# A graph layer and its mixture of experts: the expert layer done chunk by chunk between the edge columns

## The chip, the cores and the metric
The kernel runs on one core of one Trainium2 chip. The metric is the device time of one execution in microseconds (us); lower is better.

## The reference
`reference` is one message-passing layer and one mixture-of-experts layer over N = 6250 nodes of 256 features, with 106,250 edges sorted by their target node, all in float32:

```python
h = _layernorm(x) @ W_eff.T                      # W_eff: W with small entries pruned by a column norm
msg = edge_weight[:, None] * h[src]
norm_feat_msg = jnp.linalg.norm(msg, axis=1)
mask0 = (norm_feat_msg < THR_A * norm_all_msg) & ~lock      # lock: locked target, or src == dst
out = jax.ops.segment_sum(jnp.where(mask0[:, None], 0.0, msg), dst, num_segments=n) + b
x = x + out
xn = _layernorm(_layernorm(x)) * gamma + beta
top_vals, top_idx = jax.lax.top_k(xn @ Wr + br, 2)          # 2 of 8 experts for each node
y = sum over e of (gelu(xn @ W1[e] + b1[e]) @ W2[e] + b2[e]) * w_full[..., e]    # 256 -> 512 -> 256
x = x + y
```

## The kernel before, in words
P = 128 nodes are a *window*; 49 windows cover the nodes, and 7 windows (896 nodes) are a *chunk*, so there are 7 chunks. 128 edges are a *tile*; there are 831. The program is a row of blocks, each of which ends with all engines meeting.

1. **Preparation** (lines 189 to 724). The edge lists are turned into columns; nodes are normed; `h` and its row norms are computed and written to the DRAM tensor `h_rows`; a histogram of edge sources on PE (L599, operands made on DVE at L502, L505 and L509) gives the threshold. POOL meanwhile works out a table: for each chunk 132 *columns*, each a pair (edge tile, window of the chunk), since a tile can touch two windows. The table also says whether the tiles lie near a straight line (within `REACH`); if not, more rounds are made. The rows here show 833 gathers, one round.
2. **Edge columns** (L813 to L992), in the text the scatter stage. POOL gathers the `h` rows of each tile by an indirect DMA (L864) into a ring `G` of 40 slots, in *lots* of 8 tiles; before a lot it waits until the columns that used these slots are done. Per lot DVE computes the edge coefficients (L948 to L955). Per column ACT makes the kept weights by lock (`keepw`, L891), DVE the weighted one-hot matrix `S` (L984), and PE adds `S` times the gathered rows into four PSUM banks (L920). After the 132 columns of a chunk DVE adds the sums to `acc`, which holds all nodes in SBUF (L990), and PE clears the banks (L912). `S` and `keepw` are rings of 12. Every engine runs its columns in the same order, the first six chunks in a hardware loop.
3. **Routing** (L1059 to L1305), by chunks of 7 windows: bias and statistics on DVE, norm on ACT (L1232), transposes and router matmuls on PE (L1259, L1268), choice of two experts on DVE, positions by a running count on PE (L1276, L1281), and 14 indirect DMAs on POOL that write the normed rows to the slots of their experts in DRAM (L1300).
4. **Expert tiles** (L1308 to L1470). 106 tiles of 128 rows, sorted by expert: SP loads the rows (L1371) and W1 of the tile's expert, 512 KB (L1374); PE transposes (L1440), multiplies by W1 (L1450), ACT applies gelu (L1398), PE multiplies by W2 (L1459), DVE adds b2 (L1424), ACT's queue stores the tile.
5. **Combining** (L1473 to L1534). POOL gathers each node's two expert outputs (98 indirect DMAs, L1516), DVE adds them, weighted, to `acc` (L1495), SP stores the result.

## Time and profile before

| what | value |
|---|---|
| median of 3 executions | 2100.94 us (2100.84 to 2103.9) |
| the profiled execution: its own time | 2100.84 us |
| its span | 2099.1 us |
| TensorE clock granted, mean of the span | 0.773 |
| busy: PE, DVE, ACT, POOL | 63%, 43%, 31%, 50% |
| DMA traffic | 251.41 MB, mean 120 GB/s |

The span is what the profiler saw of one execution; 1.7 us of its own time lie around it. A granted clock of 1.0 is 2.4 GHz and of 0.5 is 1.2 GHz; a value between is a mixture over the stretch. A row of a group of instructions gives a line of the program, an engine and an operation, the tensor written and the ones read, how many there were, their busy time and the mean length of one in ns, and behind the bar how long the engine had been idle before them and which engine and line ended most of that ("issue": nothing that the profile shows). A row of the timeline gives start and length in us and, in brackets, the idle time before it. On PE a float32 matmul is recorded as two.

### The profile page before, as it was taken

What the parts mean: (1) busy time and instruction counts of PE and PEld (TensorE: products, weight loads), DVE (VectorE), ACT (ScalarE), POOL (GpSimd) and SP (SyncE); (2) the same over time, 40 slices, a digit from 0 to 9 for tenths busy, and PEclk for the clock granted to TensorE, in tenths of its full rate; (3) what the DMA queues carried; (4) which work ended last, traced back from release to release, by engine and by line L of the source; (5) the groups of instructions that cost most, each with busy time, mean ns of one, the idle gap of its engine ahead of it and who ended that gap; (6) DMA issues with size and microseconds to landing.
All of it is one profiled execution on the core that took longest, in us unless ns stands there. A gap on an engine that the chain in (4) does not pass through costs nothing. (4 is left out here: it accounts for less than half of the span.)

```text
span 2099.1 us, 32248 instructions
## 1 busy us (share of the span) xinstructions
PE 1324.2 (63%) x6237; PEld 1086.1 (52%) x6238; DVE 911.3 (43%) x2699; ACT 647.2 (31%) x1728; POOL 1059.2 (50%) x1155
## 2 busy tenths in 40 slices
PE   2689936656566565565565555566439999999300
PEld 2568724444444444444444443456339999999200
DVE  7988824343443443443434443365512222222223
ACT  0745213333333333333333333333213333333000
POOL 2810067767767767767767767617720000000476
PEclk6779857777767867777778778765569999999655
DMA  4021143333333333333333333332246666666354
GB/s 152 0 80 53 53 116 106 106 94 106 106 90 105 106 91 105 106 91 105 106 91 105 105 86 106 99 108 97 99 157 200 218 207 208 207 209 209 113 153 138
DMA packets 138490, 251.41 MB, mean 120 GB/s; under 512 B 23015, under 2 KB 78047, under 8 KB 138112
## 3 DMA queue, kind: packets, MB, share of 16 engines
q0 software_dynamic: 49392, 135.37, 23.4%
q1 hardware_dynamic: 73712, 101.04, 14.8%
q10 hardware_dynamic: 15264, 13.90, 1.9%
q14 instruction: 109, 0.89, 0.1%
q8 instruction: 13, 0.21, 0.0%
HBM read 208.49 MB, written 41.72 MB: 119 GB/s over the span
## 5 line engine op out<-in xcount | busy, mean ns | idle before, releaser
L864 POOL DMA_INDIRECT big<-h_rows,scratch x833 | 792.7, 952 | 301.3 <-issue 233.8
L920 PE MATMUL ps<-big 128*128 x1848 | 639.8, 518 | 435.2 <-DVE big L984 435.2
L920 PEld LDWEIGHTS ps<-big 128*128 128x128 f32 x1848 | 478.3, 267 | 600.2 <-issue 503.7
L891 ACT ACTIVATE big<-scratch,coef 128x128 f32 x924 | 376.2, 481 | 758.0 <-DVE coef L955 673.7
L984 DVE SCALAR_TENSOR_TENSOR big<-nodes,coef,big 128x128 f32<-128x128 f32 x924 | 316.7, 353 | 241.6 <-ACT big L891 186.2
L1513 POOL TENSOR_TENSOR gate<-ones 128x1 f32<-128x1 f32 x7 | 1.4, 202 | 419.9 <-DVE pos_now L1482 419.8
L1450 PE MATMUL ps<-xTt,big 128*128 128x128 f32 x1696 | 208.6, 276 | 0.0
L1398 ACT ACTIVATE hidT<-ps,param_cols 128x128 f32<-128x128 f32 x424 | 120.8, 368 | 274.1 <-PE ps L1450 240.8
L1459 PE MATMUL ps<-big,hidT 128*128 x848 | 200.5, 379 | 0.8 <-ACT hidT L1398 0.8
L1450 PEld LDWEIGHTS ps<-xTt,big 128*128 128x128 f32 x1696 | 199.0, 193 | 0.9
L948 DVE COPY coef<-scratch 128x8 f32 (+1 forms) x105 | 20.2, 192 | 370.1 <-SPq L846 370.1
L1459 PEld LDWEIGHTS ps<-big,hidT 128*128 128x128 f32 x848 | 153.1, 190 | 17.5 <-issue 1.0
L1424 DVE TENSOR_TENSOR yrow<-ps,b_b 128x256 f32<-128x256 f32 x106 | 45.0, 425 | 261.0 <-PE ps L1459 258.4
L599 PE MATMUL ps<-partA,big 128*128 128x147 bf16 x832 | 121.1, 314 | 35.3 <-DVE partA L509 35.2
L599 PEld LDWEIGHTS ps<-partA,big 128*128 128x128 bf16 x832 | 97.2, 120 | 55.7 <-DVE partA L509 40.9
L1300 POOL DMA_INDIRECT slot_inputs<-scratch,pos_slot x98 | 102.0, 1041 | 28.8 <-issue 28.8
L1516 POOL DMA_INDIRECT big<-slot_outputs,pos_now x98 | 96.8, 988 | 29.2 <-issue 29.2
L1417 DVE TENSOR_SCALAR xTt<-ps,param_cols 128x128 f32<-128x128 f32 x212 | 76.5, 403 | 61.9 <-PE ps L1440 37.2
L1495 DVE SCALAR_TENSOR_TENSOR acc<-big,weight_k,acc 128x256 f32 (+1 forms) x98 | 40.1, 480 | 89.1 <-DMA big<-slot_outputs,pos_now 89.1
L856 POOL MEMSET big<- 128x256 f32 x1 | 0.3, 316 | 152.2 <-POOLq L401 152.2
L509 DVE TENSOR_TENSOR partA<-oneA,w_parts 128x2352 bf16<-128x2352 bf16 x52 | 72.7, 1398 | 0.0
L1440 PE MATMUL ps<-ident,xrow 128*128 128x128 f32 x212 | 41.5, 278 | 49.2 <-DMA xrow<-slot_inputs 48.2
(292 smaller groups left out, 959.2 us busy)
## 6 DMA issues: line engine op xcount, KB each, us to landing
big<-in_L_ffn_W_dram SPq DMA_DIRECT2D x106, 512.0 KB, 3.8
xrow<-slot_inputs SPq DMA_DIRECT2D x106, 128.0 KB, 3.5
slot_outputs<-yrow ACTq DMA_DIRECT2D x106, 128.0 KB, 2.2
big<-h_rows,scratch POOLq DMA_INDIRECT x833, 2.8
h_rows<-scratch SPq DMA_DIRECT2D x7, 899.5 KB, 4.9
acc<-in_x_dram SPq DMA_DIRECT2D x4, 1536.0 KB
out_dram<-acc SPq DMA_DIRECT2D x6, 896.0 KB
big<-in_L_ffn_W_dram SPq DMA_DIRECT2D x1, 4096.0 KB, 17.4
```

The source lines that it names most:

```text
L509: dve.tensor_tensor(partA[:, s], oneA[:, s].unsqueeze(2).to_broadcast(all_parts), w_parts[:, bass.ds(quad, QUADS)].unsqueeze(3).to_broadca ...
L599: last = pe.matmul(ps[:, 5, 0:3 * WINDOWS], oneB[:, s, t // INNER, :, t % INNER], partA[:, s, t // INNER, :, :, t % INNER].rearrange("p a ...
L864: nc.gpsimd.indirect_dma_start(G[:, u % RING, :], None, h_dram, bass.IndirectOffsetOnAxis(ap=src_rows[:, c * PER + u, 0:1], axis=0)).then_ ...
L891: act.activation(keepw[:, k % KEEP, :], lockrow[:, bass.ds((wide + win) * P, P)], ACT.Identity, scale=coef[:, 1, bass.ds(slot, 1)], bias=c ...
L920: pe.matmul(psf[:, bass.ds(win * D, D)], S[:, k % HOTS, :], G[:, bass.ds(slot, 1), 0:D].rearrange("p a d -> p (a d)"), start=False, stop=F ...
L984: dve.scalar_tensor_tensor(S[:, k % HOTS, :], nodes[:, bass.ds(win * P, P)], coef[:, 2, bass.ds(slot, 1)], keepw[:, k % KEEP, :], ALU.is_e ...
L1300: nc.gpsimd.indirect_dma_start(xs_dram, bass.IndirectOffsetOnAxis(ap=pos_slot[:, s, k, j:j + 1], axis=0), xg[:, s, j, :], None).then_inc(s ...
L1398: last = act.activation(hidT[:, s, k, :], ps[:, 2 + s, k * P:(k + 1) * P], ACT.Gelu, bias=b1T[:, bass.ds(expert * HC + k, 1)])
L1417: last = dve.tensor_scalar(xTt[:, u % 2, k, :], ps[:, u % 2, k * P:(k + 1) * P], gamma_col[:, k:k + 1], beta_col[:, k:k + 1], ALU.mult, AL ...
L1450: last = pe.matmul(ps[:, 2 + u % 2, h * P:(h + 1) * P], w1_now[:, u % XS, k, h * P:(h + 1) * P], xTt[:, u % 2, k, :], start=(k == 0), stop ...
L1459: last = pe.matmul(ps[:, 6 + u % 2, 0:D], hidT[:, u % 2, k, :], w2_sb[:, bass.ds(expert * (HC * D) + k * D, D)], start=(k == 0), stop=(k = ...
L1516: nc.gpsimd.indirect_dma_start(y_got[:, s, k, j, :], None, ys_dram, bass.IndirectOffsetOnAxis(ap=pos_now[:, s, k, j:j + 1], axis=0)).then_ ...
```

## The change
Stages 2 to 5 become one block. A single count `g` of columns runs from 0 to `END` on every engine, and each engine issues, beside column `g`, what is due there of the expert layer of earlier chunks. Counted from the end of a chunk's own columns: its eviction at once, statistics at 3, norm on ACT from 10, transposes and router matmuls on PE window by window from 12 and 14 (one window every two columns), choice at 33, count at 35, positions at 38, and from 54 on one expert tile every `PACE` = 5 columns: the turn at that column, the product with W1 six columns on, that with W2 twelve columns on, DVE's and ACT's part of each step 4 columns (`LATE`) behind PE's. The outputs of a chunk are combined 88 and 112 columns into the chunk after the next. The last chunk has no columns after it; its steps follow each other in the same order.

Experts are sorted within a chunk, so each chunk has its own tiles: at most 2 x 7 + 8 = 22, 154 in all instead of 106. W1 is loaded for each.

POOL's queue now holds, between its lots of gathers, the 14 scatters of a chunk (behind the lot that has tile 56 of the next chunk) and the output gathers of a chunk, 7 and 7 (behind the lots with tiles 72 and 94 of the chunk after the next); the last chunk's scatters and the last two chunks' output gathers follow the last lot. The gathers number 831 and not 833, and chunks share lots. The rings of `S` and `keepw` have 11 slots instead of 12, `REACH` is 7 instead of 8, PSUM banks of the expert tiles are single and not double.

`acc` gives its room to W2, b2, the rows of three tiles and the gathered outputs. So the nodes go to DRAM (`rows`, 6.4 MB, one DMA) ahead of the columns, and each chunk is loaded into one of two slots `xc` before its eviction, written back behind it and loaded again (`xo`) to be combined. The bias `b` is added in preparation, on POOL, 7 operations of 128 x 1792. The lock row of a chunk is loaded when needed, and no longer as a whole.

The handling of irregular edge lists is another one: general loops over pairs of tiles (`gen_...`) stand ahead of the columns, with weight 0 and one turn where the table is regular: in that one turn two gathers, a chunk's lock row, DVE's coefficients, two 128 x 896 weight rows and two 128 x 896 one-hot rows, 14 matmuls and an eviction. POOL's first lot waits for its end (`gen_done`). The edge list here is regular in both: the columns lie at most 6.7 tiles off the line.

Core of the diff (the bodies of the moved steps, which keep their operations, are left out):

```diff
-COLS = 132
 PACK = 12
-REACH = 8
+REACH = 7
...
-    CHUNKS = GROUPS
-    PER = -(-TILES // CHUNKS)
-    RCOLS = CHUNKS * PER + CHUNKS
+    SIZES = [GROUP] * GROUPS
+    EACH = round(E / N)
+    WIDTHS = [(EACH + 1) * n + 6 for n in SIZES]
+    COLS = max(WIDTHS)
+    LOTS = -(-TILES // LOT)
...
+    EXPECTED = [STARTS[c] * EACH + k * EACH / (EACH + 1) for c in range(CHUNKS) for k in range(WIDTHS[c])]
+    DUE = [min([g for g in range(TOTAL) if EXPECTED[g] + REACH >= LOT * q]) for q in range(LOTS)]
...
+    MOE_AT, PACE = 54, 5
+    HID_AT, OUT_AT, LATE = PACE + 1, 2 * PACE + 2, 4
+    MTILES = [2 * n + EXPERTS for n in SIZES]
+    FIRST = [sum(MTILES[:c]) for c in range(CHUNKS + 1)]
+    CHUNK_OF = [c for c in range(CHUNKS) for _ in range(MTILES[c])]
+    TURN_AT = [COL0[c + 1] + MOE_AT + PACE * (n - FIRST[c]) for n, c in enumerate(CHUNK_OF)]
+    COMBINE_AT = [COL0[c + 2] + 88 if c + 2 <= CHUNKS else TOTAL + COLS + 88 for c in range(CHUNKS)]
+    END = COMBINE_AT[CHUNKS - 1] + 60
...
+                    pool.wait_ge(bias_in, 16)
+                    pool.wait_ge(colsq_ready, KC * GROUPS)
+                    pool.wait_ge(xn_ready_dve, (GROUP - ACT_NORMS) * GROUPS)
+                    for k in range(GROUPS):
+                        at = acc[:, k * GROUP:(k + 1) * GROUP, :]
+                        g.tensor_tensor(at, at, bias_b[:, :].unsqueeze(1).to_broadcast([P, GROUP, D]), ALU.add)
...
+            STATS_AT, STD_AT, SCALE_AT, NORM_AT, XTURN_AT, XKEEP_AT, ROUTE_AT = 3, 6, 8, 10, 12, 13, 14
+            TOP_AT, COUNT_AT, PLACE_AT, EXP_AT, SOFT_AT = 33, 35, 38, 42, 46
...
+                    for g in range(END):
+                        for c in chunks_at(g, 1):
+                            sp.wait_ge(evicted, c + 1)
+                            sp.dma_start(rows_of(c), xc[:, c % 2, 0:SIZES[c], :]).then_inc(xc_out, 16)
+                        for c in chunks_at(g, 26):
+                            if c + 2 < CHUNKS:
+                                lock_row(c + 2)
+                                sp.wait_ge(normed, STARTS[c + 1])
+                                sp.wait_ge(xc_out, 16 * (c + 1))
...
+                        for n in tiles_at(g, -8):
+                            c = CHUNK_OF[n]
+                            if n == FIRST[c]:
+                                sp.wait_ge(sent, 32 * STARTS[c + 1])
+                            if n >= XS:
+                                sp.wait_ge(turned4, n - XS + 1)
+                            row = (n - FIRST[c]) * P
+                            sp.dma_start(xrow[:, n % XS, :], xs_dram[c % 2][row:row + P, :]).then_inc(x_in4[n % XS], 16)
+                            expert = expert_of(sp, n, experts)
+                            if n >= XS:
+                                sp.wait_ge(hid_up, n - XS + 1)
+                            sp.dma_start(w1_now[:, n % XS].rearrange("p c (a h) -> p c a h", a=1),
+                                         W1.rearrange("e (c k) h -> k c e h", k=P)[:, :, bass.ds(expert, 1), :]
+                                         ).then_inc(w1_in[n % XS], 16)
...
+                    pool.wait_ge(gen_done, 1)
+
+                    def gather_lot(q):
+                        if q >= RING // LOT:
+                            pool.wait_ge(added_up, columns_on(LOT * (q - RING // LOT) + LOT - 1))
+                        for t in range(LOT * q, min(LOT * q + LOT, TILES)):
+                            nc.gpsimd.indirect_dma_start(
+                                G[:, t % RING, :], None, h_dram,
+                                bass.IndirectOffsetOnAxis(ap=src_rows[:, t, 0:1], axis=0)
+                            ).then_inc(gathered[q % (RING // LOT)], 16)
...
+                    def scatter(c):
+                        pool.wait_ge(rows_ready, c + 1)
...
+                        for j in range(SIZES[c]):
+                            for k in range(2):
+                                nc.gpsimd.indirect_dma_start(
+                                    xs_dram[c % 2],
+                                    bass.IndirectOffsetOnAxis(ap=pos_slot[:, k, j:j + 1], axis=0),
+                                    xg[:, j, :], None).then_inc(sent, 16)
...
+                    def gather_outputs(c, part):
+                        if part == 0:
+                            for s in range(2):
+                                pool.wait_ge(y_out[s], 16 * (FIRST[c + 1] // 2))
+                        for j in range(SIZES[c]):
+                            used = 2 * STARTS[c] + part * SIZES[c] + j - SIZES[c if part else c - 1] + 1
+                            if part or c:
+                                pool.wait_ge(added, used)
+                            nc.gpsimd.indirect_dma_start(
+                                y_got[:, j, :], None, ys_dram[c],
+                                bass.IndirectOffsetOnAxis(ap=pos_got[:, c, part, j:j + 1], axis=0)).then_inc(got[j], 16)
+
+                    for q in range(LOTS):
+                        gather_lot(q)
+                        for c in range(CHUNKS - 1):
+                            if q == (STARTS[c + 1] * EACH + 56) // LOT:
+                                scatter(c)
+                        for c in range(CHUNKS - 2):
+                            for part in range(2):
+                                if q == (STARTS[c + 2] * EACH + 72 + 22 * part) // LOT:
+                                    gather_outputs(c, part)
+                    scatter(CHUNKS - 1)
+                    for c in range(CHUNKS - 2, CHUNKS):
+                        for part in range(2):
+                            gather_outputs(c, part)
...
+                    for g in range(END):
+                        if g < TOTAL:
+                            add_up(g)
+                        for c in range(CHUNKS):
+                            for j in range(SIZES[c]):
+                                if g == COL0[c + 1] + ROUTE_AT + 2 * j:
+                                    route(c, j)
+                                if g == COL0[c + 1] + XTURN_AT + 2 * j:
+                                    turn_rows(c, j)
+                        for c in chunks_at(g, COUNT_AT):
+                            count(c)
+                        for n in tiles_at(g, 0):
+                            turn_tile(n)
+                        for n in tiles_at(g, HID_AT):
+                            into_hidden(n)
+                        for n in tiles_at(g, OUT_AT):
+                            out_of_hidden(n)
...
+                    for g in range(END):
+                        if g < TOTAL:
+                            hots(g)
+                        for c in chunks_at(g + 1, 0):
+                            evict(c)
+                        for c in chunks_at(g, STATS_AT):
+                            stats(c)
+                        for c in chunks_at(g, SCALE_AT):
+                            scale(c)
+                        for c in chunks_at(g, TOP_AT):
+                            choose(c)
+                        for c in chunks_at(g, PLACE_AT):
+                            assign(c)
+                        for c in chunks_at(g, SOFT_AT):
+                            softmax(c)
+                        for n in tiles_at(g, LATE):
+                            keep_tile(n)
+                        for n in tiles_at(g, OUT_AT + LATE):
+                            finish(n)
+                        for c in range(CHUNKS):
+                            for part in range(2):
+                                if g == COMBINE_AT[c] + 24 * part:
+                                    combine(c, part)
```

The order of instructions on PE. Before, in the scatter stage, PE's queue holds columns alone (L920; `big` holds S and the gathered rows):

```order
L912 MATMUL ps<-blank 128x512 x4
L767 ISA
L767 TENSOR_LOAD tab
L919 ISA
L920 ISA
L920 MATMUL ps<-big 128x256
L919 REGISTER_ALU
```

With the change, in a stretch with expert tiles (L1165 is a column, L1205 the turn of a tile, L1216 its product with W1, L1229 the product of an earlier tile with W2):

```order
L1165 MATMUL ps<-big 128x256
L1205 MATMUL ps<-ident,acc 128x128 x2
L1165 ISA
L1165 MATMUL ps<-big 128x256
L1216 MATMUL ps<-xTt,big 128x128 x8
L1165 ISA
L1165 MATMUL ps<-big 128x256
L1229 ISA
L1229 MATMUL ps<-acc,hidT 128x256
```

The three steps of three different tiles stand behind three successive columns; then two columns follow with nothing between, and the pattern begins again.

On POOL, before, the scatter stage is gathers alone (a REGISTER_ALU row stands for the wait ahead of a lot); the scatters of stage 3 are in a block of their own:

```order
L864 DMA big<-h_rows,scratch 128x257 x8
L861 REGISTER_ALU
L864 DMA big<-h_rows,scratch 128x257 x7
```

With the change, from the end of the general loops on (`slot_inputs` are the expert inputs, `slot_outputs` the outputs, `acc` the room of the gathered outputs):

```order
L1005 DMA big<-h_rows,scratch 128x257 x176
L1017 DMA slot_inputs<-scratch,pos_slot 3072x256 x14
L1005 DMA big<-h_rows,scratch 128x257 x120
L1017 DMA slot_inputs<-scratch,pos_slot 3072x256 x14
L1005 DMA big<-h_rows,scratch 128x257 x16
L1030 DMA acc<-slot_outputs,pos_got 128x256 x7
L1005 DMA big<-h_rows,scratch 128x257 x24
L1030 DMA acc<-slot_outputs,pos_got 128x256 x7
L1005 DMA big<-h_rows,scratch 128x257 x80
```

From the second chunk's tiles on, 28 other indirect DMAs stand between the gathers of each chunk; at the end 42 follow the last gather.

## Rows read from the trace of the kernel before

**Rows 1.** The page, forty equal slices of the span: busy tenths and granted clock.
```profile
PE   2689936656566565565565555566439999999300
PEclk6779857777767867777778778765569999999655
```
**Rows 2.** The page, costliest groups: busy and mean, then idle before and its releaser.
```profile
L864 POOL DMA_INDIRECT big<-h_rows,scratch x833 | 792.7, 952 | 301.3 <-issue 233.8
L920 PE MATMUL ps<-big 128*128 x1848 | 639.8, 518 | 435.2 <-DVE big L984 435.2
...
L856 POOL MEMSET big<- 128x256 f32 x1 | 0.3, 316 | 152.2 <-POOLq L401 152.2
```
**Rows 3.** The gathers' line: minimum, median and maximum ns, first and last start, and waits.
```profile
L864 POOL DMA_INDIRECT big<-h_rows,scratch x833: 940/946/1249, 267.5 to 1358.8; - x167
...
  PE ps L920: 67.5, 71
```
**Rows 4.** The evictions' line, first and last start, and the timeline around one of them.
```profile
L990 DVE TENSOR_TENSOR acc<-acc,ps x7: 2020/2021/2022, 444.5 to 1378.2; 128x1792 f32 x7
...
758.74 2.02 DVE L990 TENSOR_TENSOR acc<-acc,ps 128x1792 f32 x1 [2.29 <-PE ps L920]
...
765.17 10.19 PE L920 MATMUL ps<-big 128*128 x33 [2.47 <-DVE big L984]
767.21 0.95 POOL L864 DMA_INDIRECT big<-h_rows,scratch  x1 [7.63 <-PE ps L920]
```
**Rows 5.** Three stretches: PE, PEld, DVE, ACT, POOL busy, then granted clock, DMA.
```profile
100.00:200.00 100.00, 86.96 (x535) 73.61 (x534) 83.54 (x122) 51.49 (x164) 11.72 (x20) 0.88 0.20 70
600.00:700.00 100.00, 61.62 (x179) 46.11 (x178) 41.37 (x141) 34.64 (x85) 69.84 (x74) 0.74 0.36 97
1600.00:1700.00 100.00, 99.83 (x691) 92.22 (x690) 28.13 (x79) 30.35 (x107) 0.00 (x0) 1.00 0.62 208
```
**Rows 6.** The last burst of columns on PE, and its microsecond in which the clock rises.
```profile
1366.03 12.07 PE L920 MATMUL ps<-big 128*128 x42 [3.47 <-DVE big L984]
...
1371.00:1372.00 1.00, 1.00 (x5) 0.70 0.00 0
```
**Rows 7.** Expert tiles on the timeline, and the line of their last step.
```profile
1553.74 0.69 PE L1440 MATMUL ps<-ident,xrow 128*128 128x128 f32 x2 [46.25 <-DMA xrow<-slot_inputs]
...
1945.58 0.38 PE L1440 MATMUL ps<-ident,xrow 128*128 128x128 f32 x2
...
1949.32 0.38 PE L1440 MATMUL ps<-ident,xrow 128*128 128x128 f32 x2
...
L1424 DVE TENSOR_TENSOR yrow<-ps,b_b x106: 424/425/426, 1565.1 to 1958.6; 128x256 f32<-128x256 f32 x106
```
**Rows 8.** The page: routing's scatters and the output gathers on POOL.
```profile
L1300 POOL DMA_INDIRECT slot_inputs<-scratch,pos_slot x98 | 102.0, 1041 | 28.8 <-issue 28.8
L1516 POOL DMA_INDIRECT big<-slot_outputs,pos_now x98 | 96.8, 988 | 29.2 <-issue 29.2
```
**Rows 9.** DVE and POOL early in the program, on the timeline.
```profile
45.57 0.20 POOL L426 TENSOR_TENSOR first<-ranges,first 7x7 f32<-7x7 f32 x1
...
48.27 0.45 POOL L432 TENSOR_TENSOR scratch<-scratch 7x132 f32<-7x132 f32 x1
...
60.31 1.48 DVE L505 TENSOR_TENSOR big<-big,bcol 128x2048 bf16<-128x2048 bf16 x1
...
119.22 1.22 DVE L505 TENSOR_TENSOR big<-big,bcol 128x2048 bf16<-128x2048 bf16 x1
```
**Rows 10.** The page, DMA issues: KB each and us to landing.
```profile
xrow<-slot_inputs SPq DMA_DIRECT2D x106, 128.0 KB, 3.5
...
big<-h_rows,scratch POOLq DMA_INDIRECT x833, 2.8
```
**Rows 11.** The program's end, on the timeline.
```profile
2091.30 2.86 DVE L1495 SCALAR_TENSOR_TENSOR acc<-big,weight_k,acc 128x256 f32<-128x256 f32 x7 [5.65 <-DMA big<-slot_outputs,pos_now]
2091.82 3.20 SPq L1533 DMA_DIRECT2D out_dram<-acc  x7
```

1326 lines of the change are left out of this document (613 added, 713 removed).

## Prediction
> **What bounds the kernel now.** I read the forty slices first. PE is half busy from slice 6 to slice 26, at a granted clock between its two levels, and full at the full clock only in slices 31 to 37, the expert tiles [rows 1]. So the program is a chain of stages with different limits, and the longest is the scatter stage: from the first gather at 267.5 to the end of the last eviction, 1378.2 + 2.0, it is 1113 of the 2099 us of span [rows 3, 4].
>
> What limits it is POOL. The groups give 833 gathers of 952 ns with 233.8 us of "issue" idle beside them: (792.7 + 233.8) / 833 = 1.23 us for each, whatever the other engines do [rows 2]. POOL waited for PE's columns only 67.5 us [rows 3], in the main at chunk ends, where DVE evicts, PE clears its banks and POOL finds its ring full: 7.63 us at the end of the third chunk [rows 4]. PE stood idle 435.2 us in this stage, waiting for S, which itself waits for gathered rows [rows 2]; DVE is 41% busy in it [rows 5]. From eviction to eviction a chunk takes (1378.2 - 444.5) / 6 = 155.6 us [rows 4].
>
> Everything behind it, 1380.2 to 2099.1, is 719 us in which POOL or PE mostly stands. That is what the change can put beside the columns. The question is what a chunk of columns costs once POOL, PE and DVE carry both.
>
> **Part by part, against the profiled execution** (span 2099.1; 1.7 us around it; its own 2100.84 is the median's value within 0.1).
>
> *Preparation.* POOL gets 7 bias additions of 128 x 1792. An addition on POOL takes 0.20 us for 7 elements and 0.45 for 132 [rows 9], 2.0 ns an element, so 3.8 us each and 27 us in all. POOL has 152.2 us free there [rows 2]; but DVE, which sets the pace of the histogram, lengthened its one-hot operation from 1.22 to 1.48 us where POOL's additions of 0.45 us ran beside it [rows 9], about half of POOL's time. I take half of 27, **14 us**; the bounds are 0 and 27. The Trainium skill, "SBUF — State Buffer", section "SBUF: two separate sides", says that VectorE and GpSimd hold a shared port pair for a whole instruction and the other fully blocks; by that rule the term would be 27 and the forecast 13 later.
>
> *The general pass before the first gather.* Nothing shows it, but its pieces have neighbours: two gathers and their landing, 2 x 1.25 + 2.8 [rows 2, 10], DVE's coefficients (1.2) and four operations of 896 columns (about 0.9 each), 14 matmuls at half clock of 0.89 (below), of which half run beside DVE, an eviction of 2.0 [rows 4]. That is 5.3 + 1.2 + 3.6 + 9 + 2 = 21 and semaphores between them: **24 us**, bounds 15 and 35. First gather at 267.5 + 14 + 24 = 305.5.
>
> *The nodes' way to DRAM and back.* 6.4 MB out, W2 in and two zero fills run beside chunk 0, on SP's queue. The gathers use the same DMA engines, which were 0.36 busy in this stage and carried 208 GB/s with the tiles [rows 5]. I add **5 us** (0 to 15) to the 177.0 us from first gather to first eviction [rows 3, 4]. Eviction of chunk 0 at 487.5. The later loads of W1 have 8 columns' time or more, about 11 us, against 3.5 to land [rows 10], and are costed at nothing; without that cover each would cost 3.5 us, 132 times.
>
> *POOL's queue per chunk.* The next chunk adds 14 scatters, every later one 14 scatters and 14 output gathers. They cost (102.0 + 28.8) / 98 = 1.33 and (96.8 + 29.2) / 98 = 1.29 us [rows 8]; less their slow first ones, 1.26. So 155.6 + 17.6 = 173.2 once, and 155.6 + 35.3 = **190.9** five times.
>
> *PE's queue per chunk.* The last burst of 21 columns lasts 12.07 us, the clock rising 5.6 us into it [rows 6]: a column is 0.44 us at full clock, 0.89 at half. A tile in steady state is 1949.32 - 1945.58 = 3.74 us at full clock [rows 7]. 132 x 0.44 + 22 x 3.74 = 58 + 82 = 140, routing about 12, the gap at the eviction 6.4 [rows 4]: 159 us at full clock, under POOL's 190.9. But POOL's scatters hold back the columns behind them, and with them PE's tiles, and in the stretch with tiles a lot costs PE 8.5 x 0.44 + 1.7 x 3.74 = 10.1 us against POOL's 9.9; so PE cannot get ahead, and it has lost time to regain at each chunk end. I keep the stall of the old chunk ends (it is inside the 155.6) and add **4 us** a chunk. DVE is busy 0.41 x 155.6 = 64 us of a chunk and ACT 54 [rows 5]; with the tiles and the routing both stay under 130 by my count: neither is near.
>
> *The sum up to the last eviction:* 487.5 + 177.2 + 5 x 194.9 = 1639.2.
>
> *The tail.* Behind the last eviction nothing covers the expert layer. Eviction, statistics and first norm take 9 us; seven windows go one after the other through PE, ACT and PE, with three tiles of the sixth chunk between them (11 us), together 24; choice, count and positions 10; 14 scatters of 1.33, 19 [rows 8]; landing and the load of the first tile 6. That is 68 us to the first turn. Then 22 tiles: 106 tiles took 1959.0 - 1553.7 = 405.3, that is 106 x 3.74 + 8.8 [rows 7], so 22 x 3.74 + 8.8 = 91. Store 3, 14 output gathers 17.5, landing 2.8 [rows 10], the last addition 0.5; the last store took from 2094.2 to 2099.1, 5 [rows 11]. Together **188 us**; bounds 170 and 215.
>
> 1639.2 + 188 + 1.7 = 1829, and I forecast **1830 us**, 271 less than now. Seen from the other side: 719 us of stages behind the columns become 188, and the columns become 38 + 5 + 22 + 5 x 39 = 260 us later. The 48 more tiles (180 us of PE) are paid only within POOL's time.
>
> **Rivals.**
>
> *PE sets the pace, at the clock it has now.* In the scatter stage today PE is 62% busy and gets 0.74; in preparation it is 87% busy and gets 0.88; only with tiles alone, 99.8% busy, 1.00 [rows 5]. If it stays at 0.76 in the mixed stage, PE's work per chunk is 152 / 0.76 = 200 + 6.4 + some 11 us of waiting behind POOL's scatters = 218. Six such chunks: 487.5 + 6 x 218 + 188 + 1.7 = 1985. For it speaks that waits of some us will stay in every chunk; against it that PE will be over 80% busy.
>
> *The change makes the kernel slower.* Its mechanism is the single order on PE. A tile's matmuls stand ahead of the next column, and the tile's DVE and ACT steps ahead of their columns, only 4 columns behind. With PE at half clock, 304 + 17 = 321 us a chunk, the time would be 2603. It decides from the point where 487.5 + 6p + 189.7 = 2099, that is p = 237 us a chunk, 42 more than forecast: a mean grant of 0.69 would bring it. The grant of 0.74 with PE idle a third of the time [rows 5] speaks against that. The Trainium skill, "TensorE: Matmul & The Clock Gate", section "HAM oscillation — how this bites in real kernels", says that gaps between bursts put the clock back to half and that this can recur in every turn of a loop; the rows show just that today, and the same page has it stay high where PE is kept fed.
>
> *The chunk ends close up.* POOL's inserted scatters let PE catch up, so that the ring never fills: the stalls go (6 x 8 = 48), the allowances too (24), and preparation is not longer (14): 1744. For it speaks that a lot now needs the ring 17.6 us later at one place in a chunk; against it that this place is not at the chunk end.
>
> *The change doesn't take its path:* the general pass would run in full. The edge list is at most 6.7 tiles off the line where 7 are allowed, so this is only a slip in the table: 1 in 100, and far slower.
>
> **How the numbers follow.** The forecast's own case, POOL's queue as the limit: 0.58, between 1785 and 1880. PE's clock: 0.22, of which 0.01 within 0.2% of now. Ends closed up: 0.13. Slower: 0.07, the slip included. The range takes the first case, the third and most of the way to the second: **1745 to 1960**; some 0.17 is outside. 0.2% of now is 4 us, about what a measurement of this kernel can tell from no change. So: faster 0.92, same 0.01, slower 0.07.
>
> **What would show it.** Right: the gathers start 38 us later; evictions about 195 us apart, the first interval shorter; POOL about 0.95 us busy of each 1.25 nearly without waits; PE over 80% busy at a grant near 0.9; 68 us between the last eviction and the next turn; 190 from it to the end. The forecast is wrong if POOL waits for PE's columns or for positions (`rows_ready`) over 15 us a chunk, if evictions are more than 210 us apart, or if the gathers' own step is above 1.3 us beside a busier DVE. Then the pace is set by PE's or DVE's order, not by POOL's queue.

## The result, and the profile after

The changed kernel takes **1962.7 us** (median of four runs, 1961.6 to 1964.0) against 2101.7 us beside it: 139 us less, a ratio of 0.934 with a 95% interval of 0.932 to 0.935. The forecast was 1830 and the range ended at 1960. The direction held; about half of the gain is missing. The profiled execution has a span of 1959.6 us.

The page of the changed kernel, its busy line, forty slices and a few groups (columns as before):

```profile
PE 1394.5 (71%) x7510; PEld 1188.1 (61%) x7517; DVE 931.6 (48%) x2874; ACT 730.1 (37%) x1984; POOL 1092.2 (56%) x1163
...
PE   2647972665639985778868877688857885889494
...
POOL 2871004777567646766476746775577747730412
PEclk7778975777579988889969988789989997989697
...
L1005 POOL DMA_INDIRECT big<-h_rows,scratch x831 | 795.8, 958 | 386.7 <-issue 239.5
...
L1356 DVE SCALAR_TENSOR_TENSOR big<-nodes,coef,big 128x128 f32<-128x128 f32 x924 | 305.1, 349 | 488.6 <-ACT big L1064 403.1
...
L1017 POOL DMA_INDIRECT slot_inputs<-scratch,pos_slot x98 | 96.4, 984 | 148.6 <-DVE pos_slot L1433 120.9
L1030 POOL DMA_INDIRECT acc<-slot_outputs,pos_got x98 | 98.5, 1005 | 132.6 <-DMA slot_outputs<-yrow 59.9
```

A gather still costs POOL (795.8 + 239.5) / 831 = 1.25 us, against 1.23 in [rows 2]. The two kinds of inserted transfers cost what they did. So the terms are right one by one, and yet POOL is far from busy: its digits go down to 4 or 5 once in every chunk, and PE's are not full either, at a granted clock that is mostly 0.8 or 0.9.

The seven evictions say where the time is. First the whole line of the eviction, then the two that bound the chunk looked at below (columns: min, median and max ns, first and last start):

```profile
L1364 DVE TENSOR_TENSOR scratch<-scratch,ps x7: 2021/2022/2023, 488.1 to 1772.8; 128x1792 f32<-128x1792 f32 x7
...
L1364 DVE TENSOR_TENSOR scratch<-scratch,ps x2: 2021/2022/2022, 1128.7 to 1346.6; 128x1792 f32<-128x1792 f32 x2
```

The first eviction stands at 488.1, where 487.5 was forecast. From the last to the end it is 1959.6 - 1772.8 = 186.8, where 188 was forecast. Between them lie six chunks of (1772.8 - 488.1) / 6 = 214 us (195, 226, 219, 218, 216 and 210), where 177 and five times 195 were forecast: 133 us more. The whole error is in the chunk.

What POOL waited for in one chunk, 1128.7 to 1346.6 (the view of the waits for POOL: total, times, longest), and where (the timeline: start, length, and in brackets the idle time before it):

```profile
POOL big L1005 <- issue: 34.4, 113, 0.3
POOL big L1005 <- PE ps L1165: 19.7, 6, 8.4
POOL slot_inputs L1017 <- DVE pos_slot L1433: 6.6, 1, 6.6
POOL big L1005 <- PE ps L1205: 4.0, 1, 4.0
...
POOL acc L1030 <- DVE scratch L1479: 3.6, 2, 3.3
```

```profile
1138.74 0.95 POOL L1005 DMA_INDIRECT big<-h_rows,scratch  x1 [8.36 <-PE ps L1165]
1153.20 0.94 POOL L1005 DMA_INDIRECT big<-h_rows,scratch  x1 [4.53 <-PE ps L1165]
1168.76 0.94 POOL L1005 DMA_INDIRECT big<-h_rows,scratch  x1 [5.87 <-PE ps L1165]
1182.44 1.09 POOL L1005 DMA_INDIRECT big<-h_rows,scratch  x1 [3.99 <-PE ps L1205]
...
1198.85 1.00 POOL L1017 DMA_INDIRECT slot_inputs<-scratch,pos_slot  x1 [6.56 <-DVE pos_slot L1433]
...
1278.85 0.94 POOL L1030 DMA_INDIRECT acc<-slot_outputs,pos_got  x1 [3.32 <-DVE scratch L1479]
```

Beside its gaps of 0.3 us ("issue") POOL stops for 34 us here, and with 147 issues of 1.25 us, 184, that is the 218 of the chunk. All but one of the stops lie in the first 70 us: the ring is full, PE is behind, and at last POOL waits for the slots. From 1198.85 on POOL hardly stops. PE, in the same chunk, stands still mostly in the other part. Of its timeline, two rows behind the scatters:

```profile
1220.06 0.69 PE L1205 MATMUL ps<-ident,acc 128*128 128x128 f32 x2 [3.55 <-DMA acc<-slot_inputs]
...
1234.24 2.92 PE L1165 MATMUL ps<-big 128*128 x6 [11.79 <-DVE big L1356]
```

And DVE's first step of the edge coefficients in this gap, with the windows' view of ten of its microseconds (columns as in [rows 5], then GB/s):

```profile
1231.64 0.17 DVE L1336 COPY coef<-scratch 128x8 f32<-128x8 f32 x1 [17.20 <-DMA big<-h_rows,scratch]
...
1220.00:1230.00 10.00, 2.39 (x6) 1.49 (x6) 0.00 (x0) 0.00 (x0) 7.56 (x9) 0.50 0.87 284
```

DVE waits for the lot of gathers behind the scatters, and so does PE. POOL had issued the last of that lot by 1226.6; it took 5.0 us more until DVE began, where [rows 10] have 2.8 for a landing, at a DMA share of 0.87. Three loads of W1 were issued there between 1220.8 and 1223.0. So some 2 us of this gap may be the loads, which the prediction costed at nothing; no run moves them.

And the busy time of the engines by windows (the columns are PE, PEld, DVE, ACT, POOL, the granted clock, the DMA share, GB/s), for the second chunk, the one looked at, and the tail:

```profile
683.16:909.36 226.20, 167.80 (x899) 144.06 (x899) 95.13 (x355) 87.22 (x236) 142.59 (x148) 0.88 0.58 177
1128.70:1346.59 217.89, 166.73 (x899) 143.75 (x899) 95.47 (x356) 88.74 (x241) 142.32 (x148) 0.87 0.60 188
1772.81:1959.60 186.79, 126.33 (x826) 114.21 (x824) 56.14 (x169) 45.25 (x139) 40.16 (x42) 0.85 0.53 172
```

PE is busy 167 of 218 us at a grant of 0.87. The rival that had PE's clock as its cause named 218 us a chunk, close to the mean of 214 here, but with a grant of 0.76 and PE as the bound. Neither is there. No engine is full, so the question for the experiments is why queues that would each fit into 195 us need 218 together.

### The profile page after: what moved, and what is told of

It is laid out like the page before. It is cut to its first block and busy times, and to the rows that moved or that the text cites. A ratio compares the mean times of both kernels' runs of the same rounds, so it can differ in the third digit from the quotient of the medians.

```text
span 1959.6 us, 30368 instructions
## 1 busy us (share of the span) xinstructions
PE 1394.5 (71%) x7510; PEld 1188.1 (61%) x7517; DVE 931.6 (48%) x2874; ACT 730.1 (37%) x1984; POOL 1092.2 (56%) x1163
## 5 line engine op out<-in xcount | busy, mean ns | idle before, releaser
L1005 POOL DMA_INDIRECT big<-h_rows,scratch x831 | 795.8, 958 | 386.7 <-issue 239.5
L1165 PE MATMUL ps<-big 128*128 x1848 | 579.4, 441 | 362.6 <-DVE big L1356 362.4
L1165 PEld LDWEIGHTS ps<-big 128*128 128x128 f32 x1848 | 372.0, 220 | 463.9 <-issue 417.7
L1216 PEld LDWEIGHTS ps<-xTt,big 128*128 128x128 f32 x2464 | 319.6, 204 | 12.2 <-issue 3.8
L1216 PE MATMUL ps<-xTt,big 128*128 128x128 f32 x2464 | 320.7, 287 | 2.9 <-ACT hidT L1101 2.9
L1229 PE MATMUL ps<-acc,hidT 128*128 x1232 | 303.3, 390 | 16.1 <-issue 8.1
L1229 PEld LDWEIGHTS ps<-acc,hidT 128*128 128x128 f32 x1232 | 237.5, 196 | 53.5 <-issue 20.7
L1101 ACT ACTIVATE hidT<-ps,param_cols 128x128 f32<-128x128 f32 x616 | 175.2, 366 | 211.2 <-PE ps L1216 207.4
L1017 POOL DMA_INDIRECT slot_inputs<-scratch,pos_slot x98 | 96.4, 984 | 148.6 <-DVE pos_slot L1433 120.9
L1030 POOL DMA_INDIRECT acc<-slot_outputs,pos_got x98 | 98.5, 1005 | 132.6 <-DMA slot_outputs<-yrow 59.9
L1467 DVE TENSOR_TENSOR yrow<-ps,acc 128x256 f32<-128x256 f32 x154 | 64.8, 420 | 119.4 <-PE ps L1229 92.8
L1205 PE MATMUL ps<-ident,acc 128*128 128x128 f32 x308 | 64.4, 294 | 35.6 <-DMA acc<-slot_inputs 34.0
L1205 PEld LDWEIGHTS ps<-ident,acc 128*128 128x128 f32 x308 | 45.4, 152 | 55.4 <-DMA acc<-slot_inputs 36.6
```

The source lines that it names most:

```text
L1005: nc.gpsimd.indirect_dma_start(G[:, t % RING, :], None, h_dram, bass.IndirectOffsetOnAxis(ap=src_rows[:, t, 0:1], axis=0)).then_inc(gather ...
L1017: nc.gpsimd.indirect_dma_start(xs_dram[c % 2], bass.IndirectOffsetOnAxis(ap=pos_slot[:, k, j:j + 1], axis=0), xg[:, j, :], None).then_inc( ...
L1030: nc.gpsimd.indirect_dma_start(y_got[:, j, :], None, ys_dram[c], bass.IndirectOffsetOnAxis(ap=pos_got[:, c, part, j:j + 1], axis=0)).then_ ...
L1101: last = act.activation(hidT[:, n % 2, k, :], ps[:, HID, k * P:(k + 1) * P], ACT.Gelu, bias=b1T[:, bass.ds(expert * HC + k, 1)])
L1165: pe.matmul(psf[:, bass.ds(win * D, D)], S[:, g % HOTS, :], G[:, bass.ds(slot, 1), 0:D].rearrange("p a d -> p (a d)"), start=False, stop=F ...
L1205: last = pe.transpose(ps[:, XT, k * P:(k + 1) * P], xrow[:, n % XS, k * P:(k + 1) * P], ident[:, :])
```

## The experiments

The theories, as they stood when the first four kernels ran. **A**: POOL and PE take turns at being late, because the ring between them is too short. **B**: PE's work sets the pace. **C**: POOL's own queue sets it. The kernel before, run beside each section's kernels, had medians between 2100.6 and 2104.3 us; so a difference between kernels of different sections can be off by some us (by the ratios, up to 6).

**1. The ring, 48 deep (ring48) and 32 deep (ring32).**

```
-RING = 40
+RING = 48
```

For ring48 the third `w1_now` buffer and part of `keepw` stand elsewhere; ring32 has 32 in this place and nothing else.

> The ring of gathered edge tiles is 48 deep instead of 40 (six lots of eight; the room comes from moving the third weight buffer and part of the kept rows elsewhere, nothing else changes). The changed kernel measured 1962.7 us. Theory A, the two long queues take turns: in each chunk POOL stands still with a full ring for about 22.7 us (8.36, 4.53, 5.87, 3.99 in the chunk from 1128.7 to 1346.6 us) while PE works off the chunk end, the routing and tiles, and PE is starved later while POOL issues its scatters and output gathers; eight more tiles let POOL work 8 x 1.25 = 10 us further ahead before it stops, so a chunk gets 6 to 10 us shorter, 36 to 60 in all: 1903 to 1927. Theory B, PE's own work and its short waits on DVE and ACT set the pace whatever lies in the ring: within 8 us of 1962.7. Theory C, POOL's queue of DMA issues by itself sets it: within 8 us too, and its stalls only move.

> The ring is 32 deep (four lots). Theory A: POOL has to stop 8 x 1.25 = 10 us earlier in each chunk and PE runs dry sooner behind it: 6 to 10 us more a chunk over six or seven chunks, 2000 to 2035. Theories B and C: within 10 us of 1962.7.

Measured: 1965.7 us (ratio 0.9345, 0.9327 to 0.9363) and 2031.5 (0.9676, 0.9656 to 0.9696). Eight tiles less cost 69 us, as A had it; eight more gave nothing, against it. Where they went is in the groups of ring48:

```profile
L1009 POOL DMA_INDIRECT big<-h_rows,scratch x831 | 795.7, 958 | 307.4 <-issue 241.4 <-PE ps L1169 47.5 <-DVEq L1306 18.6
L1021 POOL DMA_INDIRECT slot_inputs<-scratch,pos_slot x98 | 96.3, 983 | 234.2 <-DVE pos_slot L1437 206.5 <-issue 27.7
```

With a ring of 40 these waits were 125.8 and 120.9 us. Now it is 47.5 and 206.5: the stop for a full ring became a stop at the scatter. The scatter stands in POOL's order behind edge tile 56, and its slots come when PE has done the count at column 35 and DVE has placed the rows at column 38. However deep the ring is, POOL is tied to PE there once a chunk. A in its simple form falls.

**2. No output gathers (no_output_gathers).**

```
                     def gather_outputs(c, part):
+                        return
...
-                            dve.wait_ge(got[j], 16 * (before_this + part + 1))
```

> POOL does not issue the 98 gathers of the experts' output rows, and the combining adds what stands in the buffer: the output rows are not brought back. Everything else is as in the changed kernel. POOL has 14 x 1.005 = 14.1 us less in a chunk's queue and no wait for the stores. Theory C (POOL's sum sets the pace): 14 to 17 us off each of about five chunks and of the tail, 70 to 100 in all: 1863 to 1893. Theory A: those gathers are one of the two places where PE runs dry, so a part of it, 5 to 12 a chunk, 1890 to 1935 with the shorter end. Theory B: only the end gets shorter, by up to 15: 1945 to 1963.

Measured: 1860.1 us (0.8854, 0.8831 to 0.8877), 102.6 less: as much as C had, a little more than its span of 100. The evictions come 199 us apart, and 12 us are in the tail.

**3. Half of each tile's products (half_products).**

```
-                            for k in range(KC):
+                            for k in range(1):
...
-                        for k in range(HC):
+                        for k in range(HC // 2):
```

> Half of the products of every expert tile are left out on PE (one of two parts of the first layer's inner dimension, two of four of the second's), so a tile takes PE about 3.74 / 2 = 1.7 to 1.9 us less at full clock, 22 x 1.8 = 40 us a chunk; loads, gelu, DVE work and all waits stay. Theory B (PE's work sets the pace): 30 to 40 us off each of six chunks and of the tail, 1700 to 1760. Theory A: PE gets ahead and the chunk falls to POOL's own work plus the waits for routing, some 190 to 200: 15 to 25 a chunk and 20 in the tail, 1800 to 1860. Theory C: only the tail gets shorter, by 20 to 40: 1925 to 1945.

Measured: 1913.3 us (0.9099, 0.9083 to 0.9115), 49 less, which no theory had. The evictions come 209 us apart instead of 214, and the tail is 18 us shorter. One chunk by the windows:

```profile
1116.10:1330.30 214.20, 139.93 (x636) 110.30 (x635) 95.05 (x356) 86.97 (x236) 144.24 (x150) 0.83 0.62 191
```

PE was busy 140 us instead of 167, although its grant was 0.83 instead of 0.87, and that gave 5 us a chunk: PE only waited longer for S, 68 us instead of 46. B falls.

So POOL's inserted transfers cost a full microsecond each, and yet POOL stands still in every chunk. That goes together only if a chunk is two stretches, one behind the other. **Theory D**: from the scatter on POOL is late (14 scatters and 14 output gathers come there, and PE runs dry). From the chunk's end to the placing PE is late (POOL stands still). The scatter ties the two.

**4. The same work at other places (outputs_early, pace4, early_pace4, scatter_late).**

outputs_early:

```
-                                if q == (STARTS[c + 2] * EACH + 72 + 22 * part) // LOT:
+                                if q == (STARTS[c + 3] * EACH + 10 + 34 * part) // LOT:
...
-    COMBINE_AT = [COL0[c + 2] + 88 if c + 2 <= CHUNKS else TOTAL + COLS + 88 for c in range(CHUNKS)]
+    COMBINE_AT = [COL0[c + 3] + 4 if c + 3 <= CHUNKS else TOTAL + COLS * (c + 2 - CHUNKS) + 88 for c in range(CHUNKS)]
```

pace4 (early_pace4 has both):

```
-    MOE_AT, PACE = 54, 5
+    MOE_AT, PACE = 54, 4
```

scatter_late:

```
-                            if q == (STARTS[c + 1] * EACH + 56) // LOT:
+                            if q == (STARTS[c + 1] * EACH + 64) // LOT:
```

> The same work; only POOL's two groups of seven output gathers of a chunk, and the combining that uses them, are moved: from edge tiles 72 and 94 of the second chunk after it to edge tiles 10 and 44 of the third. Theory D, the two queues take turns within every chunk and are tied together at the scatter: from the moment the slots are known POOL works without a stop (147 issues of all kinds) and PE runs dry behind it; from the chunk's end to the placing PE is behind and POOL stands still (about 33 us a chunk, which a ring of 48 only moved to the scatter's wait). Then 14 x 1.25 = 17.5 us of POOL's queue moves from the stretch where POOL is late into the stretch where it waits: 14 to 17 us off each of five chunks, 1875 to 1893. Theory C, the sum of POOL's queue sets the pace: nothing, 1953 to 1973, as the queue is as long as it was.

> One number: an expert tile every 4 edge columns instead of every 5, so the 22 tiles of a chunk end at column 23 of the next instead of column 44. Theory D: some 5 tiles x 3.74 = 19 us of PE work leave the stretch from the chunk's end to the placing (column 38), where PE is behind, for the stretch before the chunk's end, where PE runs dry: 8 to 19 us off each of six chunks, 1850 to 1915. Theory C: 1953 to 1973. If PE or the loads of a tile (x rows and 1 MB of weights each) can't keep a tile per 4 columns, the gain is given back there and it is above 1930.

> Both of the two changes before. Theory D: the gains add up until POOL's own queue is the bound, 147 issues x 1.25 = 184 us a chunk: chunks of 186 to 196 us, 1790 to 1850. Theory C: 1953 to 1973.

> POOL scatters a chunk's rows one lot (8 edge tiles, 10 us of its queue) later, at edge tile 64 instead of 56, so it waits less for the slots (6.6 us in the chunk looked at), but the rows arrive later before the first expert tile at column 54. Theory D: the wait was not a loss by itself, since PE was what POOL waited for; POOL has a lot more in the ring when PE passes the placing, but the first tile waits for its rows: between 5 us less and 8 us more a chunk, 1930 to 2010. Theory C: its wait of about 7 us a chunk goes, 1915 to 1930.

In outputs_early the combining moves with its gathers, and one more chunk's output gathers follow the last lot.

Measured, in this order: 1904.8 (0.9064, 0.9048 to 0.9079), 2004.7 (0.9547, 0.9526 to 0.9567), 1962.1 (0.9340, 0.9319 to 0.9361) and 1933.5 us (0.9197, 0.9179 to 0.9214).

The first decides against C: the same number of issues, elsewhere in the queue, gives 57.9 us. D is right in kind; its least gain, 70, is a fifth too large. The evictions come closer by 10 us, 62 in all, and the tail is 7 us longer. The second was expected with the wrong sign: a tile every 4 columns costs 42 us. I had taken PE to run dry up to the chunk's end; the chunk looked at shows it dry until about 1240, and then only for 5.3 us before 1262 and for 7.7 before 1303. early_pace4 misses D's 1790 to 1850 by far for the same reason: the denser tiles cost 57 us there and take back what the move had given. (A tile loads 512 KB of weights, not the 1 MB of my expectation.) With pace4 the longest stop of POOL in a chunk stands right at the chunk's end:

```profile
1169.71 0.94 POOL L1005 DMA_INDIRECT big<-h_rows,scratch  x1 [19.94 <-PE ps L1165]
```

Tiles that stand denser make PE late earlier. The scatter one lot later gave 29 us. That lies near the low end of D's wide span (1930 to 2010) and just above C's (1915 to 1930), so it does not choose between them; but it shows that the place of the scatter is worth time by itself.

**5. Why PE is late (no_routing_copies, early_spread), and two checks of D (early_late, early_pace6).** In half_products the late stretch stayed late with half of the products: POOL's slots came 66 us after the chunk's eviction instead of 70. ACT's copies of the changed kernel there (four of the seven rows of L1088):

```profile
1157.54 0.37 ACT L1088 COPY scratch<-ps 128x256 f32<-128x256 f32 x1 [1.36 <-PE ps L1175]
...
1160.84 0.37 ACT L1088 COPY scratch<-ps 128x256 f32<-128x256 f32 x1 [1.17 <-PE ps L1175]
...
1165.07 0.37 ACT L1088 COPY scratch<-ps 128x256 f32<-128x256 f32 x1 [2.05 <-PE ps L1175]
...
1171.30 0.37 ACT L1088 COPY scratch<-ps 128x256 f32<-128x256 f32 x1 [5.08 <-PE ps L1175]
```

ACT may be up to 11 columns ahead with its kept rows. But its copy of a turned window stands one column behind PE's turn in ACT's order, so ACT waits there for PE, and PE's next columns then wait for ACT and DVE (**theory E**; **F**: it is PE's work all the same).

no_routing_copies:

```
-                        act.wait_ge(xg_turned, w + 1)
...
-                        act.copy(xTg[:, w % 2].rearrange("p c n -> p (c n)"), ps[:, ROUTE, 0:D]
-                                 ).then_inc(xg_kept, 1)
+                        return
...
-                        pe.wait_ge(xg_kept, w + 1)
```

PE's routing products then read the rows that were not turned.

early_spread, on outputs_early and with a third `slot_inputs` (the turns and the routing products get `4 * j` as the copies do, and the scatter stands at edge tile 72):

```
-            STATS_AT, STD_AT, SCALE_AT, NORM_AT, XTURN_AT, XKEEP_AT, ROUTE_AT = 3, 6, 8, 10, 12, 13, 14
+            STATS_AT, STD_AT, SCALE_AT, NORM_AT, XTURN_AT, XKEEP_AT, ROUTE_AT = 3, 6, 8, 10, 12, 15, 16
-                                if g == COL0[c + 1] + XKEEP_AT + 2 * j:
+                                if g == COL0[c + 1] + XKEEP_AT + 4 * j:
...
-            TOP_AT, COUNT_AT, PLACE_AT, EXP_AT, SOFT_AT = 33, 35, 38, 42, 46
+            TOP_AT, COUNT_AT, PLACE_AT, EXP_AT, SOFT_AT = 45, 47, 50, 54, 58
...
-    MOE_AT, PACE = 54, 5
+    MOE_AT, PACE = 70, 5
```

early_late has the edits of outputs_early and scatter_late; early_pace6 those of outputs_early, `MOE_AT, PACE = 54, 6` and the third `slot_inputs`.

> Based on the changed kernel (1962.7 us). ACT's seven copies of the turned rows in each chunk, and the waits before and behind them, are left out; PE's routing products read the unturned rows instead, so their results mean nothing, while every product, scatter and tile is still done. Theory E, the slow stretch from the chunk's end to the placing is slow because ACT, which has to follow its program's order, copies one edge column behind PE's turn and so makes the kept rows of only one column ahead, so that each column there costs the chain ACT, DVE, PE (2.2 us a column in the routing's 14 columns) whatever PE has to do: about 1 us off each of 12 to 14 columns of six chunks, 60 to 85 in all, plus a few us in the tail: 1875 to 1905. Theory F, PE's own products there (routing and 8 tiles) are what takes the time: only the copies' 7 x 0.37 us and little else, 1945 to 1965.

> Based on the kernel with the output gathers moved (1904.8 us). The seven windows of a chunk are routed one in 4 edge columns instead of one in 2, with ACT's copy 3 columns behind PE's turn instead of 1; the steps behind it come 12 columns later (placing at 50), the scatter at edge tile 72, the first tile at column 70, with a third buffer of scattered rows. Theory E: ACT may be 3 columns ahead in that stretch, the columns cost what PE's own work is, and POOL neither fills its ring nor waits for the slots as long: 8 to 16 us off each of six chunks: 1810 to 1860. Theory F: PE's work is the same and only stands elsewhere, within 15 us of 1904.8.

> Based on the kernel with the output gathers moved (1904.8 us): the scatter at edge tile 64 instead of 56, as alone on the changed kernel (1933.5 against 1962.7, so 29 us less, though at most even was expected by theory D). If POOL's wait for the slots (8.95 us in the chunk looked at) is a loss of its own: 20 to 35 us less again, 1870 to 1885. If the output gathers' move has already filled the same gap: 1895 to 1905.

> Based on the kernel with the output gathers moved (1904.8 us): a tile every 6 edge columns instead of 5 (so tiles stand in all 132 columns of a chunk), with a third buffer of scattered rows. A tile every 4 columns cost 42 us alone and 57 with the gathers moved. If that came from tiles standing more densely where PE is late and not at all where it runs dry, a tile every 6 columns gives 20 to 50 us: 1855 to 1885. If it came from loads of x rows and weights that a tile each 4 columns can't wait for, a tile every 6 changes little: 1890 to 1905.

Measured: 1911.7 us (0.9088, 0.9073 to 0.9103), 1860.8 (0.8834, 0.8812 to 0.8857), 1886.8 (0.8968, 0.8948 to 0.8989) and 1870.6 (0.8893, 0.8878 to 0.8907).

Leaving the copies out gives 51.0 us, nearer to E's 60 than to F's nothing. The routing's 12 columns show it. PE's turns of a chunk, first in the changed kernel, then without the copies (shortest, median and longest in ns, first and last start):

```profile
L1175 PE MATMUL ps<-ident,scratch x14: 271/290/454, 1153.6 to 1178.4; 128*128 128x128 f32 x14
...
L1171 PE MATMUL ps<-ident,scratch x14: 271/273/308, 1121.4 to 1139.9; 128*128 128x128 f32 x14
```

That is 2.07 us a column with them and 1.54 without, 6 of the 8 us by which the evictions come closer; the rest comes elsewhere in the chunk. Of the 6, PE waited 3.8 us for S (three times), and its grant in this stretch was 0.93 against 1.00. The run takes away PE's wait for a copy as well; but in the changed kernel's trace PE never stands at its routing products (L1183), so the way goes through ACT's kept rows. My 2.2 us a column and "about 1 us off each" were too much. Spread out, the routing gives 44.0 us on outputs_early, 1 us past the small end of E's span and far outside F's; this run moves the scatter and the tiles too, so it doesn't price the copies alone. The scatter one lot later gives 18.0 us there, less than the 20 to 35 expected if the stop is a loss of its own and more than the 0 to 10 of the other case (29 alone). A tile every 6 columns gives 34.2, the counterpart of what a tile every 4 had cost; loads that come too late, the other explanation, had 15 at most.

**6. Do they add up, and what is the floor (neither, spread_pace6, spread_pace6_48, spread_pace6_lots).** neither has the edits of 2 and of no_routing_copies. spread_pace6 is early_spread with `MOE_AT, PACE = 70, 6`, and spread_pace6_48 has the ring of ring48 as well. The last:

```
-                        for q in lots_due(g):
-                            lot(q)
+                        for ahead in (range(1, 4) if g == 0 else [g + 3]):
+                            for q in lots_due(ahead):
+                                lot(q)
```

> The changed kernel without the output gathers (alone: 102.6 us less) and without the routing's copies (alone: 51.0 us less). If a chunk is one stretch at POOL's pace and then one at the pace of the chain ACT, DVE, PE, each ending where the other begins, the two savings add up, 154 us: 1800 to 1820. If the two limits lie beside each other (the time is the larger of two sums), removing one makes the other the bound and both together give clearly less or clearly more than the sum: above 1835 or below 1790.

> Output gathers moved, routing spread (1860.8 us so far), and a tile every 6 edge columns instead of 5. The chunk of 1860.8 us took 192 to 207 us. POOL's own queue is 147 issues at 1.25, 184 us. If POOL then works nearly without a stop and its queue is the bound, as the prediction had it, chunks take 186 to 195 us, 1825 to 1850, and a chunk's stalls on POOL are under 8 us. If PE or the chain stays late, it is 1850 to 1865 and POOL still waits 15 us a chunk.

> The same with the ring of 48. It gave nothing on the changed kernel, where the scatter's wait for the slots took up what the full ring no longer cost. With the scatter at edge tile 72 that tie is looser: 3 to 20 us less than the kernel with a ring of 40, if POOL still stops for a full ring there; nothing if it doesn't.

> The same as spread_pace6 (ring of 40), but DVE works out the factors of each lot of 8 edge tiles 3 columns before they are needed, instead of at the column where ACT already waits for them (ACT waited 67.5 us for them in one chunk of the kernel of 1860.8 us, part of it for POOL's gathers behind them). If that wait costs columns by itself: 5 to 25 us less than spread_pace6. If it only shows that the gathers are late: within 5 us, or some us more, since DVE then stops for the next lot with columns still to do.

Measured: 1813.0 us (0.8637, 0.8623 to 0.8652), 1823.9 (0.8688, 0.8674 to 0.8703), **1810.2** (0.8624, 0.8607 to 0.8642) and 1827.5 (0.8701, 0.8686 to 0.8717).

neither: 149.7 us less, against 102.6 + 51.0 = 153.6. The two savings add up, as two stretches behind one another do. spread_pace6 against early_spread changes one number, a tile every 6 columns for one every 5, and gives 36.9 us (31 by the ratios), so the spacing is priced twice. In the chunk from 1044.2 to 1239.4 POOL still waits 10 us, where under 8 was expected. The earlier lots gave nothing (3.6 us more): ACT's long waits for DVE's factors were waits for gathers. And the deeper ring, worth nothing before, is worth 13.8 us here; that the looser tie at the scatter makes this difference is likely and not shown, since the gathers, the routing and the tiles stand elsewhere too. The waits of POOL in spread_pace6_48, 1038 to 1227 us:

```profile
POOL big L1009 <- issue: 35.0, 115, 0.3
POOL slot_inputs L1021 <- DVE pos_slot L1439: 5.1, 1, 5.1
POOL acc L1034 <- issue: 4.0, 13, 0.3
POOL slot_inputs L1021 <- issue: 4.0, 13, 0.3
POOL big L1009 <- PE ps L1171: 0.9, 3, 0.3
```

Beside its issue gaps POOL waits 6 us, where it was 34. After a first chunk of 170 us the evictions come 190, 188, 190, 188 and 188 us apart, and the windows show PE at a better clock with the same work:

```profile
1038.00:1227.70 189.70, 157.94 (x900) 137.18 (x900) 95.94 (x356) 89.17 (x240) 140.72 (x146) 0.96 0.68 215
1227.70:1415.60 187.90, 159.52 (x899) 138.58 (x900) 96.02 (x356) 88.96 (x240) 142.56 (x149) 0.95 0.70 220
```

This is the floor that the prediction took for the whole: POOL's queue, 147 issues of 1.25 us, 184, and the few us of its waits. The tail is longer for it, 202 us instead of 187. The kernel computes the same as the changed one, in 152.5 us less, and beats both: 0.862 of the kernel before.

**7. The preparation (no_bias, bias_later).** The gathers of the main part begin at 310.9 instead of 267.5 (POOL's timeline; the first row begins the general pass):

```profile
289.31 0.61 POOL L991 COPY gen_idx<-scratch 128x2 int32 x1 [133.12 <-issue]
...
310.94 0.94 POOL L1005 DMA_INDIRECT big<-h_rows,scratch  x1 [17.50 <-DVEq L1302]
```

The histogram's last batch is made at 281.2 instead of 259.5, 21.7 us later, and DVE's pruning steps on the way to it look like this (timeline, changed kernel; POOL's seven additions run from 126.9 to 156.2):

```profile
131.18 0.17 DVE L548 RECIPROCAL col<-col 128x2 f32<-128x2 f32 x1 [0.42 <-ACT col L667]
...
131.56 0.15 DVE L550 TENSOR_SCALAR col<-col 128x1 f32<-128x1 f32 x1
131.75 3.91 DVE L551 TENSOR_SCALAR col<-col 128x2 f32<-128x2 f32 x1
135.70 0.15 DVE L552 TENSOR_SCALAR col<-col 128x1 f32<-128x1 f32 x1
135.89 4.21 DVE L553 SCALAR_TENSOR_TENSOR scratch<-WT 128x512 f32<-128x512 f32 x1
140.13 7.89 DVE L555 TENSOR_SCALAR scratch<-scratch,col 128x256 f32<-128x256 f32 x2
```

no_bias:

```
-                        g.tensor_tensor(at, at, bias_b[:, :].unsqueeze(1).to_broadcast([P, GROUP, D]), ALU.add)
+                        pass
```

bias_later, on spread_pace6_48:

```
                     pool.wait_ge(colsq_ready, KC * GROUPS)
+                    pool.wait_ge(W_ready, 1)
```

> The changed kernel (1962.7 us) without POOL's seven bias adds, so b is missing from the rows. The histogram's last batch came 21.7 us later than in the kernel before. If the adds are all of it: 19 to 22 us less, 1941 to 1944, and the first eviction at 466 to 469 us instead of 488.1. If part of it is the table of columns on POOL or the longer block: 8 to 15 us less.

> Based on spread_pace6_48 (1810.2 us): POOL's seven bias adds wait until DVE has pruned the weights, so they lie beside DVE's making of the histogram's one-hots (2.9 us a batch, POOL otherwise idle for 130 us there) instead of beside the pruning. In the changed kernel five of DVE's pruning steps, 0.23 to 0.86 us each before, end only when an add of POOL ends (3.91, 4.21 and 7.89 us rows). If an add locks DVE out of any operation on such tiles, the same 20 us are lost a little later: 1805 to 1815. If only some of DVE's operations are locked out and the one-hots are not among them, 18 to 22 us less: 1788 to 1793.

Measured: 1942.6 us (0.9241, 0.9225 to 0.9256) and 1814.1 (0.8635, 0.8621 to 0.8650). Without the adds it is 20.1 us less, the first eviction stands at 466.8 instead of 488.1, and the three long rows above read 0.23, 0.69 and 0.86 us. The adds are nearly all of the 21.7. Moved behind the pruning they save nothing (1814.1 against 1810.2, inside the span for one-hots that are held up too). The one-hots, which take 0.57, 1.22 and 1.38 us without the adds, then read (bias_later):

```profile
136.57 4.25 DVE L500 TENSOR_TENSOR oneA<-big,acol 128x784 bf16<-128x784 bf16 x1 [0.44 <-DVE WT L559]
140.74 4.98 DVE L503 TENSOR_TENSOR big<-big,bcol 128x2048 bf16<-128x2048 bf16 x1
145.63 5.13 DVE L507 TENSOR_TENSOR partA<-oneA,w_parts 128x2352 bf16<-128x2352 bf16 x1
```

## Why the prediction was half right

- **Preparation, 14 us (0 to 27):** 21.7, inside the bounds. But "I take half of 27" was the wrong reading: the lengthening in [rows 9] was taken for half of POOL's time, while the rows of 3.91 and 4.21 us above end at 135.7 and 140.1, just behind the ends of two adds at 135.6 and 139.5. The Trainium skill, "SBUF — State Buffer", section "SBUF: two separate sides", had said just this, the other engine fully blocks, and the rows agree: 3.91 us for an operation of 0.23, and 20.1 us back in no_bias. By that rule the term was 27; the adds took 29.4 us, and for the first 5 of it DVE stood waiting for PE and ACT or did small steps that were not held up.
- **General pass, 24 us (15 to 35):** 310.9 - 289.3 = 21.6 from its first index to the first gather. Right as a sum; of its parts the 9 us for 14 matmuls don't follow from 0.89 each with half of them covered, which is 6.
- **Nodes' traffic, 5 us:** from first gather to first eviction 488.1 - 310.9 = 177.2, the 177.0 of before; the term was 0. With the two above it made 487.5 against 488.1, partly by luck: the start was 5.4 us later than forecast and the traffic 5 us too dear.
- **POOL's queue per chunk, 190.9 us:** right as a sum. At the measured 1.25 us an issue it holds 184 us of issues and 7 of stops. In spread_pace6_48 the chunks take 188 to 190.
- **"I add 4 us a chunk":** this is the step that failed. The stall was sized from old chunk ends, where PE has only an eviction to catch up on. With the 7 us above the forecast left 11 us a chunk for POOL's stops; in the chunk looked at it stops for 34, and these 23 us more are the whole distance from 195 to 218. The argument compared POOL's and PE's sums, 190.9 and 159, and in the stretch with tiles 9.9 and 10.1 us a lot, and saw that PE "cannot get ahead"; it did not follow that POOL then stops. Three things make the chunk long, each with a run: the output gathers stand where POOL is already late (58 us back by moving them), ACT's copies follow PE's turn by one column (51 us by leaving them out), and the tiles stand too densely where PE is late (34 and 37 us by spreading them). The place of the scatter is a fourth (29 us, and 18 once the gathers are moved). They were not all of one base, so they don't sum to the 133. neither shows that the second adds up with leaving out the output gathers.
- **PE's work per chunk:** 140 + 12 = 152 of work at full clock, 159 with the gap. spread_pace6_48 shows 158 to 160 busy at a grant of 0.96 and 0.95, which is 152 at full clock. Right.
- **Tail, 188 us:** 186.8. In its parts: 63.1 to the next turn (68), 95.9 for 22 tiles (91), 27.8 to the end (29). PE's timeline has the two ends of the tiles:

```profile
1835.89 0.69 PE L1205 MATMUL ps<-ident,acc 128*128 128x128 f32 x2 [16.23 <-DMA acc<-slot_inputs]
...
1929.79 1.99 PE L1229 MATMUL ps<-acc,hidT 128*128 x8 [0.83 <-DVE yrow L1467]
```

- **The rivals.** PE's clock came near the number by luck, 1985 us against 1962.7 and 218 us a chunk against 214: the grant was 0.87, PE was busy 77% of the chunk looked at, and half_products shows that its work doesn't set the pace. The slower case did not come; the mean chunk stayed 23 us below its turning point of 237. The closing up of the chunk ends did not come either, since POOL's scatters stand 70 us behind the place where PE is late.
- **What would show it wrong** was named rightly: POOL waiting for columns or positions over 15 us a chunk, and evictions over 210 apart. Both came: 30 us in the chunk looked at, and 210 to 226 us from the second chunk on. The range ended at 1960 and gave these cases too little room.

What stays open: how the late stretch divides between PE's own work and the waits of ACT and DVE behind each tile (gelu, the tile's kept rows, the finish). half_products gave 5 us a chunk and the spacing of the tiles 6, and no run separates them. Nor was a faster eviction tried, or W1 loaded at another time.

## What to carry to other kernels

When work is set between the steps of a pipelined loop, don't compare the sums of the queues alone. Walk once through the period and ask in each stretch which queue is late; insert what the late queue has to do where it waits anyway. Look for the point at which two queues are tied (here the scatter, which needs the routing's result): with the tie in place a deeper buffer gave nothing, and in the kernel with all steps spread it gave 14 us. And a step that answers another engine, in an engine that works in its program's order, holds that engine's lead down to its distance in loop steps: here one column, where the ring allowed eleven. Three columns of distance were tried only together with other moves.
